# A mixture-of-experts stage on one core: softened rows in full stationary operands, the seventh half product in another bank, two mover areas, token sums in four steps

**Profile.** The page is one execution under the profiler, slowest core; times in us unless marked ns, Lnnn a source line. Parts: engine busy times, 40 slices in busy tenths (PEclk is TensorE's granted clock), DMA queues, the critical chain, the costliest instruction groups (busy, mean ns, idle before and its releaser), DMA issues. The chain is left out here.

```text
span 2992.0 us, 52841 instructions
## 1 busy us (share of the span) xinstructions
PE 2695.3 (90%) x18146; PEld 1676.7 (56%) x18396; DVE 2157.2 (72%) x4079; ACT 1654.4 (55%) x3788; POOL 1411.2 (47%) x1382
## 2 busy tenths in 40 slices
PE   6789895899999999789978999999888999999997
PEld 4667672455555555344446666666534666666664
DVE  5778897877878777588656888874776655655657
ACT  7999983656566565555347777765332232223221
POOL 3889886876667666133342111211351442333231
PEclk8999998999999999889989999999899999999999
DMA  4112114222222223410020000000211111210111
GB/s 161 40 55 76 43 33 128 57 40 43 39 43 39 42 43 71 141 36 1 1 88 16 19 15 18 19 16 15 89 38 53 64 29 64 68 64 26 68 29 67
DMA packets 154033, 149.26 MB, mean 50 GB/s; under 512 B 108722, under 2 KB 113202, under 8 KB 152403
## 3 DMA queue, kind: packets, MB, share of 16 engines
q1 hardware_dynamic: 153810, 146.49, 17.4%
HBM read 112.57 MB, written 4.52 MB: 39 GB/s over the span
## 5 line engine op out<-in xcount | busy, mean ns | idle before, releaser
L2489 POOL TENSOR_TENSOR s_state<-s_state,s_ct 128x512 f32<-128x512 f32 x256 | 326.5, 1306 | 81.4 <-DVE s_state L2664 79.0
L956 POOL TENSOR_TENSOR m_aTl<-m_prod,m_aTh 128x512 bf16<-128x512 f32 x88 | 103.2, 1173 | 553.7 <-ACT m_aTh L1040 553.7
L2664 DVE TENSOR_TENSOR_SCAN s_state<-s_decay,s_psd 128x512 f32<-128x512 f32 x256 | 301.7, 1209 | 66.3 <-ACT s_decay L2565 31.9
L2809 PE MATMUL s_psd<-ident,s_v 128*128 128x128 f32 x1024 | 163.5, 284 | 44.2 <-DVE s_state L2664 22.6
L1040 ACT ACTIVATE m_aTh<-m_prod 128x512 bf16<-128x512 f32 x88 | 55.4, 630 | 262.5 <-DVE m_prod L1256 262.5
L2565 ACT ACTIVATE s_decay<-s_dt,s_nega 128x508 f32<-128x508 f32 x256 | 181.9, 712 | 19.1 <-DVE s_state L2664 19.0
L2578 ACT ACTIVATE s_v<-s_uT,s_bT 128x512 f32<-128x512 f32 x256 | 182.5, 714 | 0.2
L1251 DVE TENSOR_TENSOR X<-m_bank,X 128x512 f32<-128x512 f32 x128 | 88.0, 690 | 124.8 <-PE m_bank L1564 124.8
L2809 PEld LDWEIGHTS s_psd<-ident,s_v 128*128 128x128 f32 x1024 | 120.7, 145 | 91.4 <-ACT s_v L2578 48.8
L1283 DVE TENSOR_TENSOR m_prod<-m_bank,m_prod 128x256 f32<-128x256 f32 x228 | 96.1, 421 | 97.0 <-ACT m_prod L1053 47.2
L2819 PE MATMUL s_psy<-ident,s_state 128*128 128x128 f32 x1024 | 156.7, 277 | 8.9 <-POOL s_state L2489 6.2
(11 more groups left out here) (554 smaller groups left out, 8990.6 us busy)
## 6 DMA issues: line engine op xcount, KB each, us to landing
s_ct<-ssm_bc SPq DMA_DIRECT2D x64, 256.0 KB, 3.1
m_scale<-moe_scale SPq DMA_DIRECT2D x64, 256.0 KB, 3.2
m_stage<-in_moe_w_dram SPq DMA_DIRECT2D x16, 768.0 KB, 4.6
m_stage<-in_moe_w_dram SPq DMA_DIRECT2D x8, 1024.0 KB, 8.0
X<-in_x_dram SPq DMA_DIRECT2D x4, 1024.0 KB, 11.5
staging<-in_xa_wq_dram SPq DMA_DIRECT2D x8, 512.0 KB, 4.2
a_cf<-in_ctxT_dram SPq DMA_DIRECT2D x16, 256.0 KB, 3.0
staging<-in_xa_wo_dram SPq DMA_DIRECT2D x8, 512.0 KB, 4.4
```

The lines of the kernel that those rows point to most:

```text
L2489: pool.tensor_tensor(h, h, ct[t % 4][:, s * P:(s + 1) * P].unsqueeze(1).broadcast_to([P, KB, P]), ALU.mult).then_inc(weighted, 1)
L2664: dve.tensor_tensor_scan(state[i % RING][:, :], decay[t % 2][:, s, :, :].rearrange("p m t -> p (m t)"), ps_d[i % 2][:, :], 0.0, ALU.mult, ...
L2809: mm = pe.transpose(ps_d[i % 2][:, m * P:(m + 1) * P], v[s][:, m * P:(m + 1) * P], fr.ident[:, :])
```

**Timings so far.**

| | us |
|---|---|
| median of three runs | 3001.54 |
| the profiled execution | 2993.76 |
| its span | 2992.0 |
| TensorE busy over the span | 2695.3 (90%) |
| VectorE busy over the span | 2157.2 (72%) |
| ScalarE busy over the span | 1654.4 (55%) |
| from 2400 to 2880 us (joint blocks): TensorE, VectorE, ScalarE busy | 455.33, 285.55, 145.81 of 480 |
| VectorE add of a half product, mean of one (L1283) | 0.42 |
| VectorE multiplies that finish a block, mean of one (L1269, L1256) | 0.78, 0.71 |

**Computes.**

```python
def _L1_ffn_ref(hidden_states, gate_w, mask_up_w, gate_proj_w, up_proj_w, down_proj_w, inv_map):
    x = hidden_states.reshape(-1, H)
    scores = jax.nn.softmax(x @ gate_w.T, axis=-1)
    topk_w, topk_idx = jax.lax.top_k(scores, TOP_K)
    w_e = jnp.zeros((N, E), x.dtype).at[jnp.arange(N)[:, None], topk_idx].add(topk_w)
    flat = w_e[:, inv_map]
    scalar = flat.sum(-1)
    soft = jax.nn.softmax(jnp.where(flat == 0, NEG_INF, flat), axis=-1)
    xg = x[:, None, :] + jnp.einsum('ngi,ghi->ngh', soft, mask_up_w)
    g = jnp.einsum('ngh,gih->ngi', xg, gate_proj_w)
    u = jnp.einsum('ngh,gih->ngi', xg, up_proj_w)
    a = jax.nn.silu(g) * u
    d = jnp.einsum('ngi,ghi->ngh', a, down_proj_w)
    y = jnp.einsum('ng,ngh->nh', scalar, d)
    return y.reshape(B, S, H)
```

**Change tried.** The softened products of the half products w, x and y take all 128 rows of softT and a mover of 128 rows, of which 64 are zero: gate's lies in `move`, up's in `move_up`, a part of the low weights that is no longer used by then. The seventh product, y, is accumulated in the bank of the third, w, instead of a bank of its own, and waits for the add that reads w. The bank that y had is used as a second area for transposing softened rows and for the mover product of gate. The token sums of a quarter are spread over four blocks with one sum in each, instead of three blocks with two, one and one.

```diff
@@ -729,7 +729,7 @@
         aTl = [fr.sb(f"m_aTl{j}", [P, IB, TW], BF16, st) for j in range(2)]
         bank = [fr.ps(f"m_bank{j}", [P, 512], F32, st) for j in range(8)]
         ps_g, ps_u, ps_d, ps_m = bank[0:2], bank[2:4], bank[4:6], bank[6:8]
-        ps_x, ps_v, ps_w, ps_z, ps_y = bank[0], bank[1], bank[2], bank[3], bank[6]
+        ps_x, ps_v, ps_w, ps_z = bank[0:4]
 
         def part(buf, kind):
 
@@ -780,6 +780,7 @@
         pick_ready = fr.sem("m_pickready")
 
         PLAIN = TQ * NB[0]
+        move_up = [part(w, "mover").rearrange("p k n -> p (k n)")[:, 0:I] for w in wlo]
         products = Count(fr, "m_products", 7)
         joined = Count(fr, "m_joined", 7)
         x_read = Count(fr, "m_xread")
@@ -838,7 +839,7 @@
             return n - PLAIN
 
         def mover_bank(c, h):
-            return ps_m[h] if c == 0 else ps_m[1]
+            return ps_m[h]
 
         FIRST_HALF, SECOND_HALF = slice(0, TH), slice(TH, TW)
         LOW_ROWS, HIGH_ROWS = slice(0, 2), slice(2, 4)
@@ -1073,9 +1074,8 @@
                         if i in (1, 2) and c + 1 < S:
                             difference_high(c + 1, 1 - j, i - 1)
                         step = n - NB[0]
-                        if 0 <= step < 3 * TQ:
-                            for i in ((0, 1), (2,), (3,))[step % 3]:
-                                sum_high(step // 3, i)
+                        if 0 <= step < 4 * TQ:
+                            sum_high(step // 4, step % 4)
                     if q == 2 and c + 1 < S:
                         mover_rows(c + 1, 1 - j)
                 if c == S - 1:
@@ -1217,12 +1217,14 @@
                     dve.wait_ge(move_mid.sem, move_mid.at(c, h + 1))
                     for lo, hi, group in SECTIONS[c][1]:
                         k = 2 * (group - SECTIONS[c][2])
-                        ins = dve.scalar_tensor_tensor(move[j][rows(h), lo:hi], move_h[rows(h), lo:hi], pmask[rows(h), k:k + 1],
+                        ins = dve.scalar_tensor_tensor((move_up if c and h else move)[j][rows(h), lo:hi], move_h[rows(h), lo:hi], pmask[rows(h), k:k + 1],
                                                        move_l[rows(h), lo:hi], ALU.mult, ALU.add)
                     ins.then_inc(move_ready.sem, 1)
                     if c:
                         dve.wait_ge(move_ready.sem, move_ready.at(c, h + 1))
-                        dve.tensor_scalar(change[j][rows(h), 0:w], move[j][rows(h), 0:w], (1.0, -1.0)[h], None, ALU.mult).then_inc(move_pair.sem, 1)
+                        dve.memset((move_up, move)[h][j][rows(h), 0:w], 0.0)
+                        dve.tensor_scalar(change[j][rows(h), 0:w], (move, move_up)[h][j][rows(h), 0:w], (1.0, -1.0)[h], None,
+                                          ALU.mult).then_inc(move_pair.sem, 1)
 
             for s in range(SEQS):
                 if not act_floats(s):
@@ -1295,7 +1297,7 @@
                 for t in tiles[:len(tiles) // 2]:
                     add_tile(*tile_of(c, q, t))
                 add(gate_two, ps_z, gate_two, 5, 6)
-                add(first, ps_y, first, 4, 7)
+                add(first, ps_w, first, 4, 7)
                 for t in tiles[len(tiles) // 2:]:
                     add_tile(*tile_of(c, q, t))
 
@@ -1347,9 +1349,8 @@
                                 for t in tiles_behind(b):
                                     add_tile(c, q - 1, t)
                         step = n - NB[0]
-                        if 0 <= step < 3 * TQ:
-                            for i in ((0, 1), (2,), (3,))[step % 3]:
-                                token_sums(step // 3, i)
+                        if 0 <= step < 4 * TQ:
+                            token_sums(step // 4, step % 4)
                         if b == 0 and q >= 2 and c == S - 1:
                             ln.vector_end(dve, q - 2)
                     if q == 2 and c + 1 < S:
@@ -1413,7 +1414,6 @@
                 g = SECTIONS[c][2]
                 if c:
                     pe.wait_ge(move_ready.sem, move_ready.at(c - 1))
-                    pe.wait_ge(softT_ready.sem, softT_ready.at(c, 2 * h))
                 else:
                     pe.wait_ge(move_ready.sem, move_ready.at(0))
                     pe.wait_ge(rt[h], RT_SOFT)
@@ -1429,11 +1429,9 @@
                 pe.wait_ge(w_low.sem, w_low.at(c))
                 if c == 0:
                     pe.wait_ge(scale_copied, 2)
-                else:
-                    pe.wait_ge(softT_ready.sem, softT_ready.at(c))
                 for h, kind in enumerate(("gate", "up")):
-                    if c and h:
-                        pe.wait_ge(move_low.sem, move_low.at(c, 1))
+                    if c:
+                        pe.wait_ge(softT_ready.sem, softT_ready.at(c, 2 * h + 2))
                     for k in range(KB):
                         for n, term in enumerate((wh, wlo)):
                             mm = pe.matmul(mover_bank(c, h)[0:M, 0:w], part(wh[j], "mover")[:, k, :], part(term[j], kind)[:, k, 0:w],
@@ -1502,7 +1500,7 @@
                 cols = slice(b * P, (b + 1) * P)
                 one, two = tokens(q, 0), tokens(q, 1)
                 here = slice(q * TH, (q + 1) * TH)
-                x, v, w, z, y = (m[:, 0:TH] for m in (ps_x, ps_v, ps_w, ps_z, ps_y))
+                x, v, w, z = (m[:, 0:TH] for m in (ps_x, ps_v, ps_w, ps_z))
                 a11, a12, s3, a22 = ([m[:, r, t] for m in (xTh, xTl)] for t, r in
                                      ((one, LOW_ROWS), (one, HIGH_ROWS), (two, LOW_ROWS), (two, HIGH_ROWS)))
                 s1, s2, s4 = ([sums[:, i, m, :, here] for m in range(2)] for i in range(3))
@@ -1512,7 +1510,7 @@
                 tiles = later_tiles(c, b)
 
                 def soft(out, h, tok):
-                    return pe.matmul(out, move[j][rows(h), cols], softT[j][rows(h), tok], start=False, stop=True)
+                    return pe.matmul(out, (move, move_up)[h][j][:, cols], softT[j][:, tok], start=False, stop=True)
 
                 def free(part):
                     if k:
@@ -1528,7 +1526,7 @@
                     pe.wait_ge(summed.sem, summed.at(q))
                 free(6)
                 half_product(z, t2, s2, True, True).then_inc(products.sem, 1)
-                free(2)
+                free(7)
                 half_product(w, t3, s3, True, False)
                 if q in (0, 2) and b == 0:
                     pe.wait_ge(move_pair.sem, move_pair.at(c - 1))
@@ -1544,9 +1542,9 @@
                 pe.matmul(z, change[j][:, cols], softT[j][:, two], start=False, stop=True).then_inc(products.sem, 1)
                 for t in tiles[:len(tiles) // 2]:
                     down_tile(*tile_of(c, q, t), j if q else 1 - j)
-                free(7)
-                half_product(y, b22, s4, True, False)
-                soft(y, 1, one).then_inc(products.sem, 1)
+                pe.wait_ge(joined.sem, joined.at(k, 2))
+                half_product(w, b22, s4, True, False)
+                soft(w, 1, one).then_inc(products.sem, 1)
                 for t in tiles[len(tiles) // 2:]:
                     down_tile(*tile_of(c, q, t), j if q else 1 - j)
 
```

**Forecast.** TensorE was taken to set the last stage's pace, busy 455.3 of 480 us, as far as VectorE's adds keep up. Gains of 37 + 14 + 5 = 56 us took 3001.5 to 2945 us, range 2924 to 2970.

**After the run.** New time over old: 0.9833, so faster.

The changed kernel takes 2949.83 us (median of four runs, 2946.87 to 2952.63); the kernel before took 2999.43 us beside it. The ratio is 0.9833 with a 95% interval of 0.9814 to 0.9852: 49.6 us less. The time lies inside the predicted range of 2924 to 2970 us.

What follows compares the result with a forecast made beforehand.

Steps and rivals of the forecast that it cites:

- the term for the full rows: Softened products in the joint blocks: about 0.20 us lost each time, 228 products, 46 us; 37 us counted.
- the two others: Outside the softened products: mover areas gain 14 us on copies plus 5 on mover reading; spreading token sums gains about zero.
- A product of 64 stationary rows between products of 128 costs 0.20 us: Joint blocks: matmul starts lie 0.20 and 0.22 us apart around it instead of 0.11, about 0.20 us lost each time.
- Half of that in the 28 blocks without down projections: Joint blocks where VectorE's adds and multiplies nearly fill the time: half the gain counted, taking 46 us to 37.
- The seventh product in the bank of the third at no cost: Joint blocks: its add follows the sixth product's by about 0.4 us; TensorE has 0.66 us of other products first.
- Two mover areas: TensorE's waits for softened-row copies (21.1 us) and first mover half (12.4) disappear; 14 and 5 us stay gained.
- Seven times "about 2 us": Copies of softened rows: of some 3 us per section about 2 stay gained, 14 us over seven sections.
- 5 us for the mover: Wait for reading the first mover half: 5 of 12.4 us counted, as VectorE's mover work delays the block behind.
- Token sums at zero: Spread sums move VectorE work from the plain section into the first joint one: about zero gain.
- The way to a slower kernel: Joint blocks: VectorE sets the pace, gains become waits, token sums add about 1.5 us in seven: 3012 us; slower 0.02.

**Why the prediction was right in its outcome, and where its terms missed.**

**Main cause.** The 49.6 us come from three parts that nearly add up when each is made alone: full rows for the softened products 23.2 us, the bank for the seventh product with the second mover area 22.6 us, and the spread token sums 5.6 us, together 51.4. The forecast was 56 us less, 2945 us; measured were 2949.83. That the two lie so close is in part luck: the term for the full rows was 14 us too large, and the two others were 9 us too small together.

**A product of 64 stationary rows between products of 128 costs 0.20 us: right.** The forecast read this from the distances of matmul starts. With full rows as the only edit the softened product starts 0.11 us after its forerunner, and a block that holds down projections takes 0.63 us less, three times 0.21; with only the banks changed the gaps of 0.20 and 0.22 us stay. So the switch between row counts costs the time, not the waits nearby. That agrees with the Trainium skill, "TensorEngine Tiling (Array Packing)", Key Properties, by which changing the tiling mode drains TensorE.

The full product with `change`, which every joint block has once, starts here in two successive blocks of the seventh section before,

```profile
2832.74 0.27 PE L1544 MATMUL m_bank<-m_softT,m_early 128*128 128x256 bf16 x1
2842.28 0.27 PE L1544 MATMUL m_bank<-m_softT,m_early 128*128 128x256 bf16 x1
```

and here after the change, 9.54 us apart before and 8.91 now:

```profile
2795.98 0.27 PE L1542 MATMUL m_bank<-m_softT,m_early 128*128 128x256 bf16 x1
2804.89 0.27 PE L1542 MATMUL m_bank<-m_softT,m_early 128*128 128x256 bf16 x1
```

**Half of that in the 28 blocks without down projections: wrong.** The forecast put 37 us on the full rows, with half of the gain counted in these blocks; full rows alone brought 23.2. In those blocks nothing was gained, 0.02 us per block over 22 of them, where the forecast had 0.3. VectorE's adds set their pace: with full rows alone, TensorE's waits for VectorE's add into the gate sum rose from 11 (6.7 us, in 7 of the 28 blocks) to 28 (14.5 us, in 21 of them). A second loss was not foreseen: six of the 28 are followed by the transposes of the softened rows, and there a faster TensorE only waited longer (3.01 us instead of 2.59). In five of the six it then ran at the lower clock for part of the next block (in one of them the mean granted clock was 0.72 over 12.1 us), and the six steps together got 2.2 us longer.

**The seventh product in the bank of the third at no cost: right.** None of TensorE's waits of more than 0.15 us in the joint blocks of the changed kernel is at a half product that takes this bank. The two parts of the bank edit were not run apart.

**Two mover areas: 19 us forecast, 22.6 measured.** The mechanism held: TensorE's waits for the copies of softened rows (21.1 us before) and for the reading of the first mover half (12.4 us) vanished. ScalarE's four copies (4.12 us in one piece) ahead of the next block's first copy left a new wait, 2.13 us in four sections of the changed kernel, 3.93 and 6.24 us in two. Too small was the term for the clock and for the plain section. Before, the clock fell with the 2.59 us of idle time at the transposes in four of six sections (mean 0.84 over 11 us in the seventh). With only the banks changed the wait was 1.50 us in five sections, the matmuls there kept their 0.11 us, and the step across the transposes (from one block's full product with `change` to the next block's) shrank from 10.97 to 8.34 us in the seventh section; in the second, where the clock had not fallen before, it shrank from 9.41 to 8.34. The plain section, where the two waits were 5.6 and 5.9 us long, gave 8.9 us alone. Seven times "about 2 us" and 5 us for the mover missed that one large section.

**Token sums at zero: wrong by 5.6 us.** The forecast had VectorE's work only move from the plain section to the first joint one. The plain section did gain, 3.6 us, but the joint one took the work without loss when only the sums were changed: counted in the same way, the step to its second block fell from 10.82 to 5.92 us, and the one across its transposes rose from 9.41 to 13.71. Inside the full change the spread sums are worth 5.4 us by the medians: with the old sums put back the changed kernel took 2955.18 us. The intervals of the two overlap, but the traces show where the time goes. Without the spread sums the part ahead of the joint blocks takes 159.3 us instead of 150.5, in which the earlier TensorE waits 5.0 us instead of 1.4 for VectorE at the border of the sections; the joint blocks take 652.2 us instead of 653.6.

**The way to a slower kernel did not come.** VectorE is the pace only in blocks without down projections; the others had room, and one gap of 0.2 us per softened product went straight into the time.

**What to carry to other kernels.**

Read the cost of a small matmul from the distance to its neighbours' starts, not from its duration: 0.28 us of duration hid 0.20 us of lost stream. Filling an operand with zeroes to keep the row count may be cheaper than a smaller product. Before counting a gain per block, ask in which blocks another engine is already as long: there it turns into a wait. And a short wait can cost more than its length when the clock falls with it: the step across the transposes took 10.97 us in the seventh section before, and 9.41 in the second, where the idle time was the same and the clock stayed.

**What was not expected of the hardware.**

Products of 64 rows are not slow among their own kind. In the plain section of the kernel before four of them, two on each half of the rows, follow each other (timeline of TensorE):

```profile
2163.24 1.89 PE L1462 MATMUL m_bank<-m_xTh,m_wl 128*128 128x512 bf16 x8
2165.07 0.61 PE L1476 MATMUL m_bank<-m_softT,m_move 64*128 64x512 bf16 x4
```

One takes 0.38 us, so the four started within 0.23 us, where four full products of 512 columns, 0.22 us apart, need 0.65: pairs on the two halves of the rows ran at the same time. Only the change of row count cost time: the first of the four starts 0.31 us after the last full product.

The clock was the other surprise. At the transposes of the softened rows it fell to its lower level with an idle time of 3.01 us in five of six sections (full rows as the only edit), with 2.59 us in four of six (kernel before), and with 1.50 us in none of five (only the banks changed). The length of the idle time alone did not decide: with 2.13 us in the changed kernel it stayed in the third, fifth and seventh sections and fell in the sixth, where the step across the transposes took 9.77 us instead of 8.44. TensorE's busy time, granted clock, DMA share and GB/s for the step in the seventh and in the sixth section:

```profile
2804.90:2813.30 8.40, 6.27 (x64) 1.00 0.08 31
2701.40:2711.20 9.80, 7.67 (x65) 0.86 0.09 28
```
